# Two products of no use, not eight, ahead of layer 2's second pair of turns, and the last two tiles taken one by one by VectorE

## Chip, cores and metric

One Trainium2 chip, one core. The metric is the device time of one execution in microseconds, the median of several executions.

## What is computed

Two blocks of a vision tower on 32 images with 25 patches of 192 channels each, 800 tokens in all. The last step, which the change touches at its end, is a normalisation of a residual sum:

```python
h = layernorm(h + L0_attn(h))     # layer 0: linear attention
h = layernorm(h + L0_ffn(h))      # layer 1: top-2 of 8 experts
h = layernorm(h + L1_attn(h))     # layer 2: softmax attention, 12 heads, two sets
h = layernorm(h + L1_ffn(h))      # layer 3: attention with experts' low-rank adapters

def layernorm(x, eps=1e-5):
    m = mean(x); v = var(x)       # over the 192 channels
    return (x - m) / sqrt(v + eps)
```

All of it is fp32.

## The kernel before

The kernel is written by hand, one instruction stream for each engine, with semaphores between them. The order of the calls in each engine's block is the order of its work, and no scheduler changes it. The 800 tokens are 8 tiles of 100 (`TT` = 8, `GT` = 100), handled in 4 pairs (`PAIRS` = 4). Token rows lie in `x_tok` (normalised) and `h_tok` (sums), one tile per column block.

**From layer 1 to layer 2.** The experts' rows come back by DMA. VectorE sums them into `h_tok`, measures each pair in `stats_of` (bn_stats, bn_aggr, then variance plus epsilon into `veps`), GpSimd takes `rstd = veps ^ -0.5` in `rsqrt`, and VectorE normalises in `normalized` (line 1691). It does this for pairs 0 and 1, then for pairs 2 and 3. TensorE turns each normalised tile to channels in `to_channels` (lines 676 and 677). ScalarE copies half of the tokens (4 tiles) out as `xpb` and `xpa` and casts them to `x_hi` and `xt_hi`; GpSimd takes what is left over as `x_lo` and `xt_lo` in `low_parts` (lines 611 and 613). GpSimd's own order is written so:

```python
            rsqrt(1, range(3))
            low_parts(0)
            rsqrt(1, range(3, 4))
            place_values(0, 0, 0, 16)
            low_parts(1)
            place_values(0, 1, 0, 16)
```

On TensorE the value products (line 924) follow the turns, and then the six q/k jobs of the first half, five products each (lines 936, 937, 938, 941 and 942); the last two of a job's products read `x_lo` and `xt_lo`, and line 940 waits for them in the first job of either half. The other four tiles' turns stand between the first jobs. `keep_busy` (line 670) issues products of the identity with a piece of the weights whose result nobody reads; an fp32 product leaves two records in the trace.

**The end.** For the last four tiles TensorE runs `turn`, `times_v` (line 979) and `project` (lines 991 and 992) per tile. `project` writes two tiles side by side into one PSUM bank (`SUM_BANK`), ScalarE's `o_out` brings it its input. `row_sums` on VectorE (line 1656) adds the residual for a pair, `stats_of` measures it, `rsqrt(3)` on GpSimd makes `rstd` and `shift_back = -mean * rstd`, `normalized_late` on ScalarE (line 1372) writes the two output tiles, and SP sends each with a DMA of its own after a wait on `x_ready`.

Of the kernel before, what the change touches and what calls it, by code (L numbers as in the profile page):

```python
# [20 lines left out]
ALU = mybir.AluOpType  # L21
# [8 lines left out]
C = 192  # L30
# [58 lines left out]
def build(nc, io):  # L89
    with ExitStack() as ctx:  # L90
# [3 lines left out]
        def sem(name):  # L94
            return ctx.enter_context(nc.semaphore(name))
# [186 lines left out]
        centred, wp_gated, wp_gates = sem("centred"), sem("wp_gated"), sem("wp_gates")  # L282
        centre_ready, shift_back_ready = sem("centre_ready"), sem("shift_back_ready")
        veps_ready, rstd_ready = sem("veps_ready"), sem("rstd_ready")
        x_ready = sem("x_ready")
        dve_chain = sem("dve_chain")
        x_cast, x_split, x_twice = sem("x_cast"), sem("x_split"), sem("x_twice")
        logits_ready, logits_read = sem("logits_ready"), sem("logits_read")
# [148 lines left out]
        @block.sync  # L437
        def _(sp):
            def load(dst, src, s):
                sp.dma_start(dst, src).then_inc(s, 16)  # L440
                return 16

            for k in range(KCH):
                load(pat[:, k, :], io["pat"][128 * k:128 * k + 128, :], patch_in[k])
                if k == 1:
                    load(pos_t[:, :, :], io["pos_t"].rearrange("p (s n) -> p s n", s=2), pos_in)
            load(w0a[:, :], io["w0a"], w0_in)
            load(w0b[:, :], io["w0b"], w0_in)
            load(consts[:, :], io["consts"], const_in)

            load(moec[:, :], io["moec"], moec_in)

            def load_block(j, e):

                if j >= WBUF:
                    sp.wait_ge(ys_done, j - WBUF + 1)
                load(weights(j), io["wt"][e], w_in[j % WBUF])

            for j in range(4):
                load_block(j, j)  # L460
            load(w1a[:, :], io["w1a"], wlate_in)
            load(w1b[:, :], io["w1b"], wlate_in)
            sp.wait_ge(conv_done, 2)
            load_block(4, 4)
            load_block(5, 5)
            for p in range(PAIRS):
                t0, t1 = 2 * p, min(2 * p + 2, TT)
                sp.wait_ge(x_ready, t1)
                n = rows(t0)
                load(io["x_rows"][GT * t0:GT * t1, :].rearrange("(t p) c -> p t c", p=n), x_tok[0:n, t0:t1, :], rows_out)  # L470
            sp.wait_ge(proj_ready, TT)
            for j in range(6, E):
                load_block(j, j)
            sp.wait_ge(expert_ready, 1)
            for j in range(E, NBLK):
                e = sp.value_load(blk_expert[0:1, j - E:j - E + 1], min_val=0, max_val=E - 1)
                load_block(j, e)

            for b in range(YBUF):
                sp.wait_ge(scattered[b], 16 * len(range(b, NBLK, YBUF)))  # L480
            for p in range(PAIRS):
                t0, t1 = 2 * p, min(2 * p + 2, TT)
                n = rows(t0)
                for k in range(TOPK):
                    r0 = T * k + GT * t0
                    load(y2[0:n, t0:t1, k, :], io["y_rows"][r0:r0 + n * (t1 - t0), :].rearrange("(t p) c -> p t c", p=n), y2_in[p])

            for t in range(TT):
                sp.wait_ge(x_ready, 3 * TT + t + 1)
                load(io["out"][GT * t:GT * t + GT, :], x_tok[0:rows(t), t, :], out_sent)  # L490
            sp.wait_ge(out_sent, 16 * TT)

# [2 lines left out]
        def _(pool):  # L495
# [160 lines left out]
            rsqrt(2, range(2, 4))  # L656
            place_values(1, 0, 0, 16)
            place_values(1, 1, 0, 16)
            rsqrt(3)

        PREP = 12

# [2 lines left out]
        def _(pe):  # L665
            def keep_busy(bank, n, width=128):


                for _ in range(n):
                    pe.matmul(ps[:, bank, 0:width], ident, w1a[:, 0:width] if width > 128 else ident, start=True, stop=True)  # L670
# [312 lines left out]
            def project(u, wa, wb):  # L983

                pe.wait_ge(o1_done, u + 1)
                if u % 2 == 0:
                    wait(pe, summed, PAIRS + u // 2)
                t = u % G
                cols = slice(GT * t, GT * t + GT)
                out = ps[0:GT, SUM_BANK, (t % 2) * C:(t % 2) * C + C]  # L990
                pe.matmul(out, oa[:, cols], wa, start=True, stop=False)  # L991
                pe.matmul(out, ob[:, cols], wb, start=False, stop=True).then_inc(rows_ready, 1)  # L992

# [40 lines left out]
            to_channels(2, 0)  # L1034
            to_channels(2, 1)
            pe.wait_ge(summed, 2)
            keep_busy(3, 4, 384)
            to_channels(2, 2)
            to_channels(2, 3)
            keep_busy(3, 1, 384)  # L1040
# [176 lines left out]
        def _(act):  # L1217
# [150 lines left out]
            def normalized_late(layer, p):  # L1368

                act.wait_ge(shift_back_ready, PAIRS * (layer - 1) + p + 1)  # L1370
                for t in (2 * p, 2 * p + 1):
                    act.activation(x_tok[0:GT, t, :], h_tok[0:GT, t, :], ACT.Identity, bias=shift_back[0:GT, t:t + 1], scale=rstd[0:GT, t:t + 1]).then_inc(x_ready, 1)
# [145 lines left out]
            p1T_out(15)  # L1518
            o_out(14)
            normalized_late(3, 0)  # L1520
            normalized_late(3, 1)
            o_out(15)
            normalized_late(3, 2)
            normalized_late(3, 3)


        @block.vector
        def _(dve):
# [130 lines left out]
            def stats_of(layer, pair, res=None):  # L1659

                t0, t1 = 2 * pair, min(2 * pair + 2, TT)
                n = rows(t0)

                if layer == 1:
                    dve.wait_ge(y2_in[pair], 16 * TOPK)
                    for t in range(t0, t1):
                        ins = dve.scalar_tensor_tensor(h_tok[0:n, t, :], y2[0:n, t, 0, :], pick_at[0:n, 1, t:t + 1], res[0:n, t, :], ALU.mult, ALU.add)
                    ins.then_inc(y2_half, 1)
                    dve.wait_ge(y2_half, pair + 1)
                    for t in range(t0, t1):  # L1670
                        ins = dve.scalar_tensor_tensor(h_tok[0:n, t, :], y2[0:n, t, 1, :], pick_at[0:n, 1, TT + t:TT + t + 1], h_tok[0:n, t, :], ALU.mult, ALU.add)  # L1671
                    ins.then_inc(summed, 1)
                elif layer == 0:
                    dve.wait_ge(proj_ready, t1)
                if layer:
                    dve.wait_ge(summed, PAIRS * (layer - 1) + pair + 1)
                for t in range(t0, t1):
                    ins = dve.bn_stats(stats[0:n, t, :], sum_of(t) if layer == 0 else h_tok[0:n, t, :])  # L1678
                link(ins)
                for t in range(t0, t1):  # L1680
                    ins = dve.bn_aggr(mv[0:n, t, :], stats[0:n, t, :])
                link(ins)
                if layer != 1:
                    dve.tensor_scalar(neg_mean[:, t0:t1], mv[:, t0:t1, 0], -1.0, None, ALU.mult)
                dve.tensor_scalar(veps[:, t0:t1], mv[:, t0:t1, 1], EPS, None, ALU.add).then_inc(veps_ready, 1)  # L1685

            def normalized(layer, pair):
                dve.wait_ge(rstd_ready, PAIRS * layer + pair + 1)
# [298 lines left out]
            stats_of(3, 1)  # L1987
            row_sums(3, 2)
            stats_of(3, 2)
            row_sums(3, 3)  # L1990
            stats_of(3, 3)


# [111 lines left out]
```

## Time and profile before

| | |
|---|---|
| median of 3 runs | 285.16 us (285.12, 285.16, 286.58) |
| the profiled execution | 287.04 us, its span 285.2 us |
| TensorE (PE) | busy 263.5 us, 92% of the span |
| VectorE (DVE) | 157.4 us, 55% |
| ScalarE (ACT) | 130.1 us, 46% |
| GpSimd (POOL) | 130.3 us, 46% |
| granted TensorE clock, mean | 0.979 of full |
| chain of work that ended last | TensorE 70%, VectorE 17%, ScalarE 4%, DMA 3%, GpSimd 2% |

The span is the time from the first to the last instruction of the profiled execution; its own time has 1.84 us more around it. Busy shares are averages over stages that differ. The chain names, at each moment, the work that the end of the program waited for. A granted clock of 1.00 is TensorE's upper level (2.4 GHz), 0.50 its lower one (1.2 GHz).

### The profile page before, as it was taken

How to read it: one execution, taken by the hardware profiler on the slowest of the kernel's cores; microseconds unless marked ns; L12 is line 12 of the kernel's file. 1: busy time of each engine (PE TensorE's matmuls, PEld its weight loads, DVE VectorE, ACT ScalarE, POOL GpSimd, SP SyncE). 2: the span in 40 equal slices, each digit the busy share in tenths (PEclk: the TensorE clock that was granted, in tenths of full speed). 3: DMA queues.
4: the chain of work that ended last, by engine and by line, in shares of the span. 5: the costliest groups of instructions: out<-in, count | busy, mean ns of one | idle time of the engine just before them, and what ended most of it. 6: DMA issues, size and time to landing. Idle time of an engine off the chain costs nothing.

```text
span 285.2 us, 6806 instructions
## 1 busy us (share of the span) xinstructions
PE 263.5 (92%) x2641; PEld 221.6 (78%) x2641; DVE 157.4 (55%) x472; ACT 130.1 (46%) x362; POOL 130.3 (46%) x197
## 2 busy tenths in 40 slices
PE   8989998968999999999999959999999999999990
PEld 8968678734999999999999627986877766767880
DVE  4776886896312332213320079349889845871872
ACT  5567868312433244422444004786545263234452
POOL 8762210314457565876432314878656125201631
PEclk9998999997999999999999999999999999999996
DMA  7999970052288999999300240000000000000012
GB/s 231 382 433 418 255 290 11 19 193 84 57 308 317 305 343 345 336 337 305 158 18 28 59 144 0 0 2 2 2 7 0 3 0 2 2 0 2 2 31 57
DMA packets 10010, 39.16 MB, mean 137 GB/s; under 512 B 1490, under 2 KB 5330, under 8 KB 7187
## 3 DMA queue, kind: packets, MB, share of 16 engines
q1 hardware_dynamic: 8059, 34.80, 34.3%
q0 software_dynamic: 1920, 3.93, 5.0%
q8 instruction: 21, 0.34, 0.5%
q14 instruction: 10, 0.08, 0.1%
HBM read 35.54 MB, written 3.19 MB: 136 GB/s over the span
## 4 chain that ended last, share of the span: by engine, by line
PE 70%; DVE 17%; ACT 4%; DMA 3%; issue 3%; POOL 2%; ACTq 0%; SPq 0%; DVEq 0%; POOLq 0%
PE ps L899 14%; PE ps L877 10%; PE ps L887 5%; PE ps L924 5%; PE ps L1016 4%; PE ps L979 4%; PE ps L954 3%; PE ps L786 2%; PE ps L991 2%; PE ps L686 2%; DVE st L1874 2%; PE ps L670 2%; PE ps L992 1%; DVE stats L1678 1%; DVE s L1866 1%
## 5 line engine op out<-in xcount | busy, mean ns | idle before, releaser
L626 POOL COPY v_bd<-v_f 32x192 f32<-32x192 f32 x64 | 22.3, 348 | 29.8 <-issue 24.4
L1339 ACT ACTIVATE hid<-ps,w1t 128x128 f32<-128x128 f32 x72 | 19.9, 375 | 35.1 <-PE ps L888 31.5
L670 PE MATMUL ps<-w1a,consts 128*128 128x384 f32 (+1 forms) x84 | 31.2, 507 | 1.8 <-DVE h_tok L1671 1.8
L547 POOL TENSOR_TENSOR rstd<-veps,neg_half 128x2 f32<-128x2 f32 x16 | 11.2, 700 | 47.1 <-DVE veps L1685 47.0
L577 POOL DMA_INDIRECT y_rows<-ys,to_row x20 | 19.8, 988 | 25.6 <-DVE ys L1827 23.2
L571 POOL DMA_INDIRECT xs<-x_rows,from_row x20 | 19.6, 980 | 22.2 <-PE ps L865 11.1
L1814 DVE COPY xga<-ps 128x128 f32<-128x128 f32 x20 | 5.8, 292 | 40.2 <-PE ps L865 40.0
L899 PE MATMUL ps<-w1t,hid 128*128 128x192 f32 x144 | 24.6, 326 | 0.0
L670 PEld LDWEIGHTS ps<-w1a,consts 128*128 128x128 f32 x84 | 15.7, 199 | 10.6 <-DVE h_tok L1671 2.4
L899 PEld LDWEIGHTS ps<-w1t,hid 128*128 128x128 f32 x144 | 23.3, 190 | 0.0
L1859 DVE TENSOR_REDUCE st<-ps 128x24 f32<-128x600 f32 (+1 forms) x16 | 9.9, 621 | 18.6 <-PE ps L954 18.5
L877 PE MATMUL ps<-xga,w1t 128*128 128x128 f32 x144 | 18.7, 280 | 0.5 <-DVE xga L1814 0.5
L979 PEld LDWEIGHTS ps<-p1T,v_bd 128*64 128x64 f32 x384 | 16.1, 137 | 3.7 <-issue 2.6
L877 PEld LDWEIGHTS ps<-xga,w1t 128*128 128x128 f32 x144 | 17.3, 191 | 1.4 <-issue 0.7
L979 PE MATMUL ps<-p1T,v_bd 128*64 128x25 f32 x384 | 17.8, 221 | 0.0
L954 PE MATMUL ps<-k_bd,qT 64*32 64x100 f32 (+1 forms) x640 | 12.0, 245 | 0.6 <-DVE s L1866 0.6
L954 PEld LDWEIGHTS ps<-k_bd,qT 64*32 64x32 f32 (+1 forms) x640 | 7.9, 104 | 5.4 <-issue 3.5
L1409 ACT ACTIVATE e<-s 128x600 f32<-128x600 f32 (+1 forms) x16 | 9.3, 581 | 6.0 <-DVE s L1866 3.9
L634 POOL TENSOR_TENSOR e<-e,st 128x600 f32<-128x600 f32 x8 | 9.6, 1201 | 5.0 <-DVE st L1877 4.8
L1219 ACT ACTIVATE p1T<-ps 128x384 f32<-128x384 f32 x16 | 7.8, 489 | 8.3 <-PE ps L966 8.0
L1816 DVE COPY xgb<-ps 64x128 f32<-64x128 f32 x40 | 11.1, 278 | 0.6
L1827 DVE TENSOR_TENSOR ys<-ps,w1t 128x192 f32<-128x192 f32 x12 | 4.3, 358 | 12.8 <-PE ps L899 12.8
(298 smaller groups left out, 691.4 us busy)
## 6 DMA issues: line engine op xcount, KB each, us to landing
w1t<-in_wt SPq DMA_DIRECT2D x12, 1256.0 KB, 9.6
w1t_mid<-in_wt SPq DMA_DIRECT2D x3, 1256.0 KB, 9.9
w1t_top<-in_wt SPq DMA_DIRECT2D x3, 1256.0 KB, 10.8
pat<-in_pat SPq DMA_DIRECT2D x6, 496.0 KB, 6.0
w1t_low<-in_wt SPq DMA_DIRECT2D x2, 1256.0 KB, 8.7
w1a<-in_w1a SPq DMA_DIRECT2D x1, 1322.0 KB
y<-y_rows SPq DMA_DIRECT2D x8, 150.0 KB
w1b<-in_w1b SPq DMA_DIRECT2D x1, 835.2 KB
```

The lines of the kernel that those rows point to most:

```text
L571: pool.indirect_dma_start(xs[:, b, :], None, io["x_rows"], bass.IndirectOffsetOnAxis(from_row[:, j:j + 1], 0)).then_inc(gathered[b], 16)
L577: pool.indirect_dma_start(io["y_rows"], bass.IndirectOffsetOnAxis(to_row[:, j:j + 1], 0), ys[:, b, :], None).then_inc(scattered[b], 16)
L626: pool.tensor_copy(dst, src).then_inc(v_placed, 1)
L670: pe.matmul(ps[:, bank, 0:width], ident, w1a[:, 0:width] if width > 128 else ident, start=True, stop=True)
L877: mm = pe.matmul(hidden_out(j, k), w[:, 128 * k:128 * k + 128], xga[:, j % 2, :], start=(opens and k % HALF_HC == 0), stop=not opens, skip ...
L887: pe.matmul(hidden_out(j, k), w[0:CB, tail], xgb[0:CB, j % 2, :], start=(opens and k == 0), stop=not opens, skip_group_check=True)
L899: mm = pe.matmul(ps[:, Y_BANK[j % 2], 0:C], hid[:, j % 2, 128 * k:128 * k + 128], w[:, OUT_AT + C * k:OUT_AT + C * k + C], start=(k == 0), ...
L924: mm = pe.matmul(values_out(g), padded(x, g), w, start=(k == 0 and g % 2 == 0), stop=(k == len(terms) - 1), skip_group_check=True)
L954: mm = pe.matmul(ps[32 * i:32 * i + 32, first + bank, GT * stack:GT * stack + heads * N], qT[row:row + n, stack, g // 4, at:at + 32], k_bd ...
L979: mm = pe.matmul(ps[rr:rr + 64, OUT_BANK, at:at + N], v_bd[:, IG * (u % G) + i, b, :], p1T[:, u % 2, b, 32 * i:32 * i + N], start=True, st ...
L1016: return pe.matmul(ps[:, FF_BANKS[k], 0:HALF], w[:, FF_COLS[k]:FF_COLS[k] + 128], images(x, n), start=start, stop=stop)
L1339: ins = act.activation(hid[:, j % 2, 128 * k:128 * k + 128], hidden_out(j, k), ACT.Relu, bias=weights(j)[:, B1_AT + k:B1_AT + k + 1])
```

## The change

The second group of useless products, ahead of the turns of tiles 2 and 3 in layer 2, has one product in place of four, so two records in place of eight. In layer 3 the first three pairs are handled as before. Tiles 6 and 7 are summed, measured and normalised one at a time by VectorE: `last_tile` and `last_normalized` are new, tile 7's product goes to PSUM bank 6, GpSimd makes their `rstd` one column at a time without a `shift_back`, and their stores wait on a semaphore of their own, `x_last`. ScalarE takes `o_out(15)` ahead of the second pair's normalisation and no longer has the last pair's.

```diff
--- before.py
+++ after.py
@@ -282,7 +282,7 @@
         centred, wp_gated, wp_gates = sem("centred"), sem("wp_gated"), sem("wp_gates")
         centre_ready, shift_back_ready = sem("centre_ready"), sem("shift_back_ready")
         veps_ready, rstd_ready = sem("veps_ready"), sem("rstd_ready")
-        x_ready = sem("x_ready")
+        x_ready, x_last = sem("x_ready"), sem("x_last")
         dve_chain = sem("dve_chain")
         x_cast, x_split, x_twice = sem("x_cast"), sem("x_split"), sem("x_twice")
         logits_ready, logits_read = sem("logits_ready"), sem("logits_read")
@@ -486,7 +486,10 @@
                     load(y2[0:n, t0:t1, k, :], io["y_rows"][r0:r0 + n * (t1 - t0), :].rearrange("(t p) c -> p t c", p=n), y2_in[p])
 
             for t in range(TT):
-                sp.wait_ge(x_ready, 3 * TT + t + 1)
+                if t < TT - 2:
+                    sp.wait_ge(x_ready, 3 * TT + t + 1)
+                else:
+                    sp.wait_ge(x_last, t - TT + 3)
                 load(io["out"][GT * t:GT * t + GT, :], x_tok[0:rows(t), t, :], out_sent)
             sp.wait_ge(out_sent, 16 * TT)
 
@@ -656,7 +659,12 @@
             rsqrt(2, range(2, 4))
             place_values(1, 0, 0, 16)
             place_values(1, 1, 0, 16)
-            rsqrt(3)
+            rsqrt(3, range(3))
+            for t in (TT - 2, TT - 1):
+                at = 4 * PAIRS + t - TT + 2
+                pool.wait_ge(veps_ready, at)
+                pool.tensor_tensor(rstd[:, t:t + 1], veps[:, t:t + 1], neg_half[:, t:t + 1], ALU.pow).then_inc(rstd_ready, 1)
+                pool.wait_ge(rstd_ready, at)
 
         PREP = 12
 
@@ -987,7 +995,7 @@
                     wait(pe, summed, PAIRS + u // 2)
                 t = u % G
                 cols = slice(GT * t, GT * t + GT)
-                out = ps[0:GT, SUM_BANK, (t % 2) * C:(t % 2) * C + C]
+                out = ps[0:GT, 6, 0:C] if u == 2 * G - 1 else ps[0:GT, SUM_BANK, (t % 2) * C:(t % 2) * C + C]
                 pe.matmul(out, oa[:, cols], wa, start=True, stop=False)
                 pe.matmul(out, ob[:, cols], wb, start=False, stop=True).then_inc(rows_ready, 1)
 
@@ -1034,7 +1042,7 @@
             to_channels(2, 0)
             to_channels(2, 1)
             pe.wait_ge(summed, 2)
-            keep_busy(3, 4, 384)
+            keep_busy(3, 1, 384)
             to_channels(2, 2)
             to_channels(2, 3)
             keep_busy(3, 1, 384)
@@ -1518,10 +1526,9 @@
             p1T_out(15)
             o_out(14)
             normalized_late(3, 0)
+            o_out(15)
             normalized_late(3, 1)
-            o_out(15)
             normalized_late(3, 2)
-            normalized_late(3, 3)
 
 
         @block.vector
@@ -1683,6 +1690,23 @@
                 if layer != 1:
                     dve.tensor_scalar(neg_mean[:, t0:t1], mv[:, t0:t1, 0], -1.0, None, ALU.mult)
                 dve.tensor_scalar(veps[:, t0:t1], mv[:, t0:t1, 1], EPS, None, ALU.add).then_inc(veps_ready, 1)
+
+            def last_tile(t):
+
+                at = 3 * PAIRS + t - TT + 2
+                src = ps[0:GT, 6 if t == TT - 1 else SUM_BANK, 0:C]
+                dve.wait_ge(rows_ready, TT + t + 1)
+                dve.tensor_tensor(h_tok[0:GT, t, :], src, x_tok[0:GT, t, :], ALU.add).then_inc(summed, 1)
+                dve.wait_ge(summed, at)
+                link(dve.bn_stats(stats[0:GT, t, :], h_tok[0:GT, t, :]))
+                link(dve.bn_aggr(mv[0:GT, t, :], stats[0:GT, t, :]))
+                dve.tensor_scalar(veps[:, t:t + 1], mv[:, t:t + 1, 1], EPS, None, ALU.add).then_inc(veps_ready, 1)
+
+            def last_normalized(t):
+
+                dve.wait_ge(rstd_ready, 4 * PAIRS + t - TT + 2)
+                dve.tensor_scalar(x_tok[0:GT, t, :], h_tok[0:GT, t, :], mv[0:GT, t, 0:1], rstd[0:GT, t:t + 1],
+                                  ALU.subtract, ALU.mult).then_inc(x_last, 1)
 
             def normalized(layer, pair):
                 dve.wait_ge(rstd_ready, PAIRS * layer + pair + 1)
@@ -1987,8 +2011,10 @@
             stats_of(3, 1)
             row_sums(3, 2)
             stats_of(3, 2)
-            row_sums(3, 3)
-            stats_of(3, 3)
+            last_tile(TT - 2)
+            last_tile(TT - 1)
+            last_normalized(TT - 2)
+            last_normalized(TT - 1)
 
 
 def kernel(**inputs):
```

VectorE at the end of the program, before:

```order
L1656 TENSOR_TENSOR h_tok<-ps,x_tok 100x384
L1678 BN_STATS stats<-h_tok 100x6 x2
L1681 BN_AGGR mv<-stats 100x2 x2
L1684 TENSOR_SCALAR neg_mean<-mv 128x2
L1685 TENSOR_SCALAR veps<-mv 128x2
L90 UNCONDITIONAL_BRANCH
```

and with the change:

```order
L1699 TENSOR_TENSOR h_tok<-ps,x_tok 100x192
L1701 BN_STATS stats<-h_tok 100x6
L1702 BN_AGGR mv<-stats 100x2
L1703 TENSOR_SCALAR veps<-mv 128x1
L1699 TENSOR_TENSOR h_tok<-ps,x_tok 100x192
L1701 BN_STATS stats<-h_tok 100x6
L1702 BN_AGGR mv<-stats 100x2
L1703 TENSOR_SCALAR veps<-mv 128x1
L1708 TENSOR_SCALAR x_tok<-h_tok,mv,rstd 100x192 x2
L90 UNCONDITIONAL_BRANCH
```

One sum of two tiles has become two chains of four instructions, and the two normalisations stand behind both.

ScalarE at the end, before (`oa` and `ob` are `o_out`'s):

```order
L1219 ACTIVATE oa<-ps 128x100
L1219 ACTIVATE ob<-ps 64x100
L1372 ACTIVATE x_tok<-h_tok,shift_back,rstd 100x192 x4
L1219 ACTIVATE oa<-ps 128x100
L1219 ACTIVATE ob<-ps 64x100
L1372 ACTIVATE x_tok<-h_tok,shift_back,rstd 100x192 x4
L90 UNCONDITIONAL_BRANCH
```

and with the change:

```order
L1227 ACTIVATE oa<-ps 128x100
L1227 ACTIVATE ob<-ps 64x100
L1380 ACTIVATE x_tok<-h_tok,shift_back,rstd 100x192 x2
L1227 ACTIVATE oa<-ps 128x100
L1227 ACTIVATE ob<-ps 64x100
L1380 ACTIVATE x_tok<-h_tok,shift_back,rstd 100x192 x4
L90 UNCONDITIONAL_BRANCH
```

The last `oa` and `ob` stand behind two normalisations in place of four, and the last two of all are gone.

## Rows read from the trace of the kernel before

**Rows 1.** Chain of waits, in order of time: start us, us, what
```profile
171.57 2.61 PE ps L670 x8
```

**Rows 2.** Timeline, 171 to 175: start us, us, engine, line, operation, tiles, shapes
```profile
171.43 0.67 DVE L1691 TENSOR_SCALAR x_tok<-h_tok,mv,rstd 100x192 f32<-100x192 f32 x2 [0.31 <-POOL rstd L547]
...
174.56 0.51 ACT L1219 ACTIVATE xpb<-ps 64x400 f32<-64x400 f32 x1 [18.06 <-PE ps L677]
```

**Rows 3.** Timeline, 277 to 282; in brackets the idle time before and its releaser
```profile
277.11 0.49 PE L992 MATMUL ps<-w1b,ob 65*100 65x192 f32 x2
...
277.38 0.16 DVE L1685 TENSOR_SCALAR veps<-mv 128x2 f32<-128x2 f32 x1
...
277.69 0.25 PEld L991 LDWEIGHTS ps<-w1a,oa 128*100 128x100 f32 x2 [0.41 <-ACT ob L1219]
...
278.62 0.56 DVE L1656 TENSOR_TENSOR h_tok<-ps,x_tok 100x384 f32<-100x384 f32 x1 [1.08 <-PE ps L992]
...
280.23 0.16 DVE L1685 TENSOR_SCALAR veps<-mv 128x2 f32<-128x2 f32 x1
...
280.53 0.69 POOL L547 TENSOR_TENSOR rstd<-veps,neg_half 128x2 f32<-128x2 f32 x1 [1.89 <-DVE veps L1685]
...
281.53 0.98 ACT L1372 ACTIVATE x_tok<-h_tok,shift_back,rstd 100x192 f32<-100x192 f32 x2 [1.86 <-POOL shift_back L550]
```

**Rows 4.** Timeline of GpSimd (POOL), 174 to 188
```profile
174.82 0.72 POOL L547 TENSOR_TENSOR rstd<-veps,neg_half 128x2 f32<-128x2 f32 x1 [3.43 <-DVE veps L1685]
...
176.23 0.96 POOL L611 TENSOR_TENSOR x_lo<-xpa,x_hi 128x400 fp32r<-128x400 f32 x1 [0.69 <-ACT x_hi L1219]
...
177.15 0.95 POOL L613 TENSOR_TENSOR xt_lo<-xpb,xt_hi 64x400 fp32r<-64x400 f32 x1
...
178.18 0.69 POOL L547 TENSOR_TENSOR rstd<-veps,neg_half 128x2 f32<-128x2 f32 x1
...
179.09 6.43 POOL L626 COPY v_bd<-v_f 32x192 f32<-32x192 f32 x16 [0.21 <-ACT v_f L1219]
...
185.60 0.96 POOL L611 TENSOR_TENSOR x_lo<-xpa,x_hi 128x400 fp32r<-128x400 f32 x1
...
186.51 0.95 POOL L613 TENSOR_TENSOR xt_lo<-xpb,xt_hi 64x400 fp32r<-64x400 f32 x1
```

**Rows 5.** Timeline of TensorE: line 941 of two q/k jobs
```profile
178.79 0.34 PE L941 MATMUL ps<-x_lo,wqk_hi 128*128 128x400 f32 x1
...
187.70 0.34 PE L941 MATMUL ps<-x_lo,wqk_hi 128*128 128x400 f32 x1
```

**Rows 6.** VectorE's instructions: by form (busy us, mean ns); line 1691 (ns min/median/max)
```profile
L1678 DVE BATCH_NORM_STATS2 stats<-h_tok 100x6 f32<-100x192 f32 x24 | 7.4, 352 | 0.3
...
L1681 DVE BATCH_NORM_AGGREGATE mv<-stats 100x2 f32<-100x6 f32 x24 | 3.0, 166 | 0.4
...
L1691 DVE TENSOR_SCALAR x_tok<-h_tok,mv,rstd x8: 368/378/1056, 170.5 to 179.2; 100x192 f32<-100x192 f32 x8
...
L1827 DVE TENSOR_TENSOR ys<-ps,w1t 128x192 f32<-128x192 f32 x12 | 4.3, 358 | 12.8 <-PE ps L899 12.8
```

**Rows 7.** Timeline, 170 to 179: VectorE's normalisations beside GpSimd
```profile
170.46 0.66 DVE L1691 TENSOR_SCALAR x_tok<-h_tok,mv,rstd 100x192 f32<-100x192 f32 x2
...
170.70 0.69 POOL L547 TENSOR_TENSOR rstd<-veps,neg_half 128x2 f32<-128x2 f32 x1 [1.81 <-DVE veps L1685]
...
177.16 1.35 DVE L1691 TENSOR_SCALAR x_tok<-h_tok,mv,rstd 100x192 f32<-100x192 f32 x2
```

**Rows 8.** Busy time by stretch of 5 us, then granted clock, DMA share, GB/s
```profile
20.00:25.00 5.00, 4.83 (x19) 3.77 (x18) 4.23 (x11) 2.96 (x9) 2.82 (x3) 0.66 1.01 417
...
60.00:65.00 5.00, 2.19 (x22) 1.21 (x21) 4.53 (x9) 0.40 (x3) 0.00 (x0) 1.00 0.76 276
...
65.00:70.00 5.00, 4.56 (x10) 2.23 (x10) 3.39 (x18) 1.46 (x2) 2.54 (x3) 0.66 0.11 32
...
165.00:170.00 5.00, 2.97 (x9) 1.44 (x8) 4.48 (x15) 0.00 (x0) 0.76 (x1) 1.00 0.57 165
```

## Prediction

> **What bounds the kernel now.** I read the chain of waits first. Most of it is TensorE's, and the pieces in order of time say where. Two places bear on this change. From 171.57 to 174.18 the chain runs through eight records of line 670 [rows 1], which are the four useless products ahead of the second pair of turns (each product leaves two records, so one costs 2.61 / 4 = 0.65 us). Nothing needs their output. The data that the turns behind them need is there earlier: the two normalisations of that pair start at 171.43 and take 0.67, so they end at 172.10 [rows 2]. ScalarE's copy of the turned half starts only at 174.56 [rows 2], after the turns. So here TensorE holds up real work with work of no use.
>
> The second place is the end, where TensorE is done and a single-file chain remains: sum on VectorE at 278.62, statistics, `veps` at 280.23, GpSimd's power at 280.53, two ScalarE normalisations from 281.53 that end at 282.51 [rows 3], then the last stores. From 278.62 to 282.51 is 3.89 us, each engine working on a pair of tiles while the next one waits.
>
> **Part 1: six records fewer on TensorE.** At the turns the saving is 3 x 0.65 = 1.96 us. The remaining product ends at 171.57 + 0.65 = 172.22, after the normalisations at 172.10, so no new wait opens there. ScalarE's copy moves from 174.56 to about 172.6, and the value products and the following copies move with it.
>
> What is late next is GpSimd. Its queue is in order, and it takes the reciprocal root of the third pair of tiles before it makes the low parts `x_lo` and `xt_lo` of the first half. That root runs from 174.82 to 175.54 and waits for VectorE's statistics [rows 4], which do not depend on TensorE, so it does not move. Today `x_lo` starts at 176.23 because it waited 0.69 for ScalarE [rows 4]; that wait would end 1.96 earlier, at 174.27, while the root is not yet begun. So `x_lo` starts at 175.54 + 0.08 = 175.62 and moves by 0.61, not 1.96. `xt_lo` then ends at 175.62 + 0.92 + 0.95 = 177.49 (0.92 from start to start, 0.95 its own). The first q/k job's fourth product (line 941), which needs both, starts at 178.79 today [rows 5]. It can now start at 177.55, so 1.24 us are left of 1.96, and TensorE waits about 0.7 us ahead of it.
>
> The same queue takes a second cut. After `xt_lo` come the fourth root (0.69, from 177.57, ends 178.26) and the sixteen value copies, today from 179.09 [rows 4], of which 0.21 was a wait for ScalarE that goes. They start at 178.34, 0.75 earlier, and take 6.43 as before. The second `x_lo` and `xt_lo` follow: today 185.60 and 186.51 to 187.46 [rows 4], then 186.71. Line 941 of the second half's first job starts at 187.70 today [rows 5], 0.19 after GpSimd would have allowed it; it now starts at 186.76. **That is 0.94 us saved**, and I take it as 0.95. Behind this point TensorE, VectorE and ScalarE wait for one another and for no transfer, so I let the shift run to the end unchanged. Bounds: 1.96 if none of GpSimd's order matters; 0 below, if some other wait has the same end; 0.6 to 1.25 is where the two cuts leave it. The clock, a possible loss, is a rival below.
>
> **Part 2: the end, tile by tile.** The product of tile 6 ends at 277.11 + 0.49 = 277.60 [rows 3]; VectorE is free at 277.38 + 0.16 = 277.54. So it need not wait for tile 7 until 278.62: it starts on tile 6 at 277.64. One tile costs four instructions. The sum of 192 columns out of PSUM has its nearest row in the 0.358 us of `ys` of the same width [rows 6]; one statistics instruction is 0.352, one aggregation 0.166 [rows 6], `veps` 0.16 [rows 3]; with about 0.03 between dependent ones that is 277.64 + 0.36 + 0.03 + 0.35 + 0.03 + 0.17 + 0.03 = 278.61 for the start of `veps`, and tile 7 can follow 0.08 later, at 278.69. Its product ends before 278.62 already today, so VectorE is the later one. Tile 7's `veps` ends at 278.69 + 0.97 + 0.16 = 279.82. GpSimd starts 0.14 later (280.23 + 0.16 to 280.53 [rows 3]), at 279.96. Its power on one column is in no row: for two it is 0.69 [rows 3], and halving it gives 0.35; I take 0.6, near the row, as I do not know how much of it is fixed. Then 0.04 and a normalisation of 0.378 on VectorE [rows 6]: 280.56 + 0.04 + 0.38 = 280.98. Today the last normalisation ends at 282.51, so **1.5 us are saved** (1.75 with the half power, 1.45 with the whole). Of these, 0.57 is `veps` that ends at 279.82 instead of 280.39, 0.09 the shorter power, 0.27 the missing `shift_back` with its handover (0.31 from power to normalisation, then 0.04), and 0.60 one normalisation behind it instead of two. Tile 6's own power and normalisation (279.75 to 280.13) lie beside tile 7's statistics and power.
>
> Edits that I cost at nothing: bank 6 for tile 7's product, whose cover is that nothing else uses the bank by then; `o_out(15)` ahead of the second pair's normalisation on ScalarE. Today TensorE's last weight load waits 0.41 for it at 277.69 [rows 3]; moved, that product ends up to 0.2 us earlier, but VectorE comes to it only at 278.69. If VectorE were faster than I think, this 0.2 would count. ScalarE's second and third pairs move back by up to 0.9 us and end near 279.7, ahead of tile 6; their stores are sent before it, and SP's count of waits is the same.
>
> At tile 6 an old row speaks of two engines at once. When a VectorE normalisation started at 177.16, 0.01 after GpSimd's subtraction, the pair took 1.35 instead of 0.66, and the longest single one 1056 ns against 378; when it started first, at 170.46, GpSimd's power from 170.70 still took 0.69 [rows 7, 6]. Here VectorE starts at 279.75, GpSimd at 279.96, as in the harmless case. The Trainium skill ("SBUF — State Buffer", Who interferes with whom) says that whichever of the two starts first holds the shared port pair and the other is fully blocked. By that rule the power would wait from 279.96 to 280.13 and the gain would be 0.17 smaller; the trace agrees at 177.16 and shows no such block at 170.46.
>
> **Sum.** The profiled execution took 287.04 us, 1.84 more than its span of 285.2. Minus 0.95 and 1.5 it is 284.6, the span 282.75. The median of the three runs is 285.16, 1.9 below the profiled one's time; I take the same 2.45 from it: **282.7 us**.
>
> **The rivals.**
> A. GpSimd's order does not bind and all 1.96 arrive: 281.7. For it: each GpSimd cut is under 1 us. Against it: the root's start is tied to VectorE by row. 7%.
> B. Part 1 gives nothing, another wait ends in the same place: 283.7. 5%.
> C. The single-tile instructions cost what pairs cost. A pair's chain today takes 278.62 to 280.39, 1.77 us [rows 3]; twice that from 277.64 ends at 281.18, and with 0.14 + 0.69 + 0.04 + 0.38 the end is 282.4, a gain of 0.1: 284.1. Against it: the means of single records in rows 6. 4%.
> D. The power gets in first and blocks tile 6's normalisation (as at 177.16): tile 7's starts 0.38 later, 283.1. 3%.
> E. The clock falls. It stood at full (2.4 GHz) through 165 to 170 with TensorE busy for 2.97 of 5 us [rows 8], and the removed products are work that kept it busy just behind. It fell to 1.2 GHz twice elsewhere: the stretches 20 to 25 and 65 to 70 have a mean of 0.66, so (1 - 0.66) / 0.5 x 5 = 3.4 us each at half, the second after a stretch with only 2.19 of 5 us busy [rows 8]. One such fall in the q/k jobs costs 3.4 / 2 = 1.7 us: 284.4. 8%. The Trainium skill ("TensorE: Matmul & The Clock Gate", The HAM clock gate) says that the throttled clock is the default, that activity releases it and idling brings it back; it speaks against this change.
> F. **Slower than before:** the clock falls at the shortened stretch, near 173, and stays down through the value products and both halves' q/k jobs, where the chain is nearly all TensorE. Twice the fall of rows 8, 6.8 us at half, costs 3.4; with the first half's scores also doubled, some 8 us, it costs 4: 286.7. It decides from 2.45 x 2 = 4.9 us at half clock on. Against it: after the change TensorE is still busy most of 171 to 177. 4%.
> That the change doesn't do what it says can be left out: the order of both engines shows it.
>
> **Numbers.** The forecast has 69%, with its own range of 282.0 to 283.5 (start 0.6 to 1.25; end 1.1 with D's block to 1.9 with the half power and a little of ScalarE's 0.2). The range that leaves out A, most of E, and F runs from 281.8 to 284.2. A measurement of this kernel can tell about 0.5%, 1.4 us, from no change. Below 283.7 lie the forecast, A, D and half of B: 82%. Within 0.5% lie C, E and the rest of B: 14%. Above: F, 4%.
>
> **What would show it.** Right: two records of the useless product at 171.4; the first `x_lo` directly behind the third root, and TensorE waiting for `xt_lo` both in the first and the seventh job; everything from 190 on earlier by 0.9 to 1.0; a last `x_tok` about 3.4 us after tile 6's product instead of 4.9. Wrong: `x_lo` before the root, a granted clock under 1 between 170 and 190, a power of one column far from 0.6, or a shift that changes between 190 and 275.

## The result and the profile after

The changed kernel takes 285.13 us (median of 20 runs, 283.63 to 285.83), the kernel before 285.75 us in the same comparison (20 runs, 285.12 to 287.49). The ratio is 0.9961, with an interval of 0.9943 to 0.9979: about 1.1 us faster, a difference that exists but lies within the 0.5% set as the bound of "no change". The forecast was 2.45 us. Its 282.7 us started from a three-run median of 285.16, which lay at the low end of the scatter of this kernel; taken from 285.75 it would have been 283.3. Either way the measured time lies above the forecast range. What has to be explained is 1.1 (interval 0.6 to 1.6; the two medians alone differ by 0.62) against 2.45.

The profiled execution took 284.4 us, its span is 282.6 us, the mean granted clock 0.988 (before: 287.04, 285.2 and 0.979). These spans cannot be subtracted. Ahead of the first changed instruction both programs are the same, yet the first normalisation of layer 1 starts at 170.46 before and at 169.15 after, and over the ten profiles of this study that start lies anywhere from 168.55 to 172.61. So I count everything from that start, called t0 below. From there to the end, stretches that two kernels have in common repeat to about 0.05 us between their profiles, and the change is worth 114.74 - 113.45 = **1.29 us**.

The start of layer 2 in the changed kernel, timeline 169 to 187 (start us, us, engine, line, operation, tiles, shapes, and in brackets the idle time before and its releaser):

```profile
169.15 0.66 DVE L1715 TENSOR_SCALAR x_tok<-h_tok,mv,rstd 100x192 f32<-100x192 f32 x2
...
170.09 0.83 PE L678 MATMUL ps<-w1a,consts 128*128 128x384 f32 x2
...
171.31 0.51 ACT L1227 ACTIVATE xpb<-ps 64x400 f32<-64x400 f32 x1 [16.11 <-PE ps L685]
...
173.51 0.72 POOL L550 TENSOR_TENSOR rstd<-veps,neg_half 128x2 f32<-128x2 f32 x1 [3.43 <-DVE veps L1692]
...
174.05 1.45 DVE L1678 SCALAR_TENSOR_TENSOR h_tok<-y,pick_at,h_tok 100x192 f32<-100x192 f32 x2
...
174.31 0.97 POOL L614 TENSOR_TENSOR x_lo<-xpa,x_hi 128x400 fp32r<-128x400 f32 x1
...
175.24 1.07 POOL L616 TENSOR_TENSOR xt_lo<-xpb,xt_hi 64x400 fp32r<-64x400 f32 x1
...
176.36 0.45 PE L949 MATMUL ps<-x_lo,wqk_hi 128*128 128x400 f32 x1 [0.65 <-POOL xt_lo L616]
176.47 0.17 DVE L1692 TENSOR_SCALAR veps<-mv 128x2 f32<-128x2 f32 x1
...
176.54 0.66 DVE L1715 TENSOR_SCALAR x_tok<-h_tok,mv,rstd 100x192 f32<-100x192 f32 x2
...
176.78 0.69 POOL L550 TENSOR_TENSOR rstd<-veps,neg_half 128x2 f32<-128x2 f32 x1 [0.47 <-DVE veps L1692]
...
177.54 6.38 POOL L629 COPY v_bd<-v_f 32x192 f32<-32x192 f32 x16
...
184.00 0.96 POOL L614 TENSOR_TENSOR x_lo<-xpa,x_hi 128x400 fp32r<-128x400 f32 x1
...
184.92 0.96 POOL L616 TENSOR_TENSOR xt_lo<-xpb,xt_hi 64x400 fp32r<-64x400 f32 x1
...
185.93 0.45 PE L949 MATMUL ps<-x_lo,wqk_hi 128*128 128x400 f32 x1 [0.24 <-POOL xt_lo L616]
```

One useless product (two records, 0.83 with the first record's slower start) stands where four stood [rows 1], and ScalarE's copy starts 2.16 after t0 instead of 4.10 [rows 2]. All 1.94 us arrive there. Then they are used up: `x_lo` starts directly behind the third root, 5.16 after t0 (before 5.77 [rows 4]). The pair of sums at 174.05, VectorE's second sum of the fourth pair, overlaps it and takes 1.45. In the kernel before, every such pair took 0.75. The same sums and the `veps` behind them in the kernel before, timeline 175 to 178:

```profile
175.37 0.75 DVE L1671 SCALAR_TENSOR_TENSOR h_tok<-y,pick_at,h_tok 100x192 f32<-100x192 f32 x2
...
177.09 0.17 DVE L1685 TENSOR_SCALAR veps<-mv 128x2 f32<-128x2 f32 x1
```

The collision isn't new, it has moved. Before, `xt_lo` lay on the third pair's normalisation (1.35 for 0.66 [rows 7]); at 176.54 that one takes 0.66 again, and in both kernels it ends 8.05 after t0. But the fourth pair's `veps`, which GpSimd waits for, stood ahead of the old collision and stands behind the new one.

Line 949, which was line 941 [rows 5], starts 7.21 after t0 in the first job (before 8.33, so 1.12 are left) and 16.78 after t0 in the seventh (before 17.24, so 0.46 are left).

VectorE's two kinds of sums of the experts' rows, four records of each, from 170 to 178 (ns min/median/max, first and last start):

```profile
L1674 DVE SCALAR_TENSOR_TENSOR h_tok<-y,pick_at,x_tok x4: 411/412/413, 170.7 to 173.6; 100x192 f32<-100x192 f32 x4
L1678 DVE SCALAR_TENSOR_TENSOR h_tok<-y,pick_at,h_tok x4: 414/419/1111, 171.5 to 174.4; 100x192 f32<-100x192 f32 x4
```

Three of the four second sums take 0.42 and one takes 1.11 us: the single one that lies on `x_lo`.

The end of the changed kernel, timeline 275 to 280:

```profile
275.42 0.49 PE L1000 MATMUL ps<-w1b,ob 65*100 65x192 f32 x2
...
275.94 0.36 DVE L1699 TENSOR_TENSOR h_tok<-ps,x_tok 100x192 f32<-100x192 f32 x1
...
277.02 0.35 DVE L1699 TENSOR_TENSOR h_tok<-ps,x_tok 100x192 f32<-100x192 f32 x1
...
278.01 0.15 DVE L1703 TENSOR_SCALAR veps<-mv 128x1 f32<-128x1 f32 x1
278.08 0.37 DVE L1708 TENSOR_SCALAR x_tok<-h_tok,mv,rstd 100x192 f32<-100x192 f32 x1
278.31 0.56 POOL L666 TENSOR_TENSOR rstd<-veps,neg_half 128x1 f32<-128x1 f32 x1 [0.52 <-DVE veps L1703]
278.90 0.38 DVE L1708 TENSOR_SCALAR x_tok<-h_tok,mv,rstd 100x192 f32<-100x192 f32 x1 [0.45 <-POOL rstd L666]
```

Tile 6's product ends at 275.91, the last normalisation at 279.28: 3.37 later, where it was 4.91 (277.60 to 282.51 [rows 3]). That is 1.54 us. But what matters is where the program ends. Each engine has closing instructions of its own, all on line 90; the one called `DRAIN` stands behind the engine's last work (duration in ns, start in us). Those of the kernel before, then of the changed one:

```profile
L90 POOLq DRAIN  x1: 3333/3333/3333, 281.7 to 281.7; - x1
L90 SPq COMPARE_BRANCH  x1: 33/33/33, 284.3 to 284.3; - x1
...
L90 SPq EVENT_SEMAPHORE  x1: 17/17/17, 285.2 to 285.2; - x1
```

```profile
L90 POOLq DRAIN  x1: 3333/3333/3333, 279.1 to 279.1; - x1
L90 SPq COMPARE_BRANCH  x1: 33/33/33, 281.0 to 281.0; - x1
...
L90 SPq EVENT_SEMAPHORE  x1: 17/17/17, 282.6 to 282.6; - x1
```

SP goes on when its last store has landed (its branch at 284.3, now 281.0), and then waits: 0.7 us before, 1.4 us now, as a line of SP's own waits says (us in total, number, longest; before, then after):

```profile
SPq L90 <- PEq L90: 0.7, 1, 0.7
```

```profile
SPq L90 <- PEq L90: 1.4, 1, 1.4
```

The view puts this wait down to TensorE's queue, whose drain had ended over 4 us before the wait began. The one that is really late is GpSimd: its drain takes 3.33 us and ends at 285.0 before and at 282.4 now, 0.2 ahead of the end of the span. So the end follows GpSimd's last instruction, and that one moved from 3.89 to 2.96 after tile 6's product: 0.93, not 1.54.

The granted clock (busy time by stretch of the changed kernel: length; busy us of TensorE, its weight loads, VectorE, ScalarE and GpSimd; clock; DMA share; GB/s):

```profile
20.00:25.00 5.00, 4.28 (x38) 3.62 (x38) 3.84 (x11) 3.61 (x12) 2.35 (x3) 1.00 1.02 419
60.00:65.00 5.00, 2.19 (x20) 1.29 (x20) 4.50 (x14) 1.55 (x3) 0.00 (x0) 0.92 0.74 271
65.00:70.00 5.00, 4.11 (x13) 2.15 (x12) 3.04 (x14) 0.17 (x1) 3.52 (x4) 0.74 0.16 47
165.00:275.00 110.00, 104.22 (x1414) 80.26 (x1414) 79.90 (x216) 54.17 (x132) 50.55 (x100) 1.00 0.03 7
```

It stands at full, 2.4 GHz, from 165 on, past TensorE's last product, which ends at 276.56 (the stretch from 277 to 279 still shows 1.00). The fall at 20 to 25 [rows 8] is missing this time, ahead of every changed instruction. Whether that is part of why the two spans differ by 2.6 is not shown: over the ten profiles t0 does not follow this fall. The kernel `n2` below has it (0.66) and its t0 is 169.81; `pool_late` doesn't (1.00) and has the latest, 172.61.

### The profile page after: what moved, and what is told of

The parts are those of the page before. It is cut to its first block, busy times and chain, and to the rows that moved or that the text cites. A ratio compares the mean times of both kernels' runs of the same rounds, so it can differ in the third digit from the quotient of the medians.

```text
span 282.6 us, 6796 instructions
## 1 busy us (share of the span) xinstructions
PE 260.1 (92%) x2635; PEld 218.5 (77%) x2635; DVE 158.8 (56%) x475; ACT 129.2 (46%) x360; POOL 130.7 (46%) x197
## 4 chain that ended last, share of the span: by engine, by line
PE 66%; DVE 20%; POOL 3%; DMA 3%; issue 3%; ACT 3%; SPq 0%; POOLq 0%; DVEq 0%
PE ps L907 14%; PE ps L885 10%; PE ps L895 5%; PE ps L987 5%; PE ps L1024 4%; PE ps L932 3%; PE ps L962 3%; PE ps L999 2%; PE ps L794 2%; POOL v_bd L629 2%; PE ps L694 2%; PE ps L1000 2%; PE ps L974 1%; DVE st L1898 1%; DVE h_tok L1678 1%
## 5 line engine op out<-in xcount | busy, mean ns | idle before, releaser
L550 POOL TENSOR_TENSOR rstd<-veps,neg_half 128x2 f32<-128x2 f32 x15 | 10.5, 702 | 45.6 <-DVE veps L1692 45.5
L678 PE MATMUL ps<-w1a,consts 128*128 128x384 f32 (+1 forms) x78 | 29.3, 508 | 1.8 <-DVE h_tok L1678 1.8
L678 PEld LDWEIGHTS ps<-w1a,consts 128*128 128x128 f32 x78 | 14.5, 199 | 9.7 <-DVE h_tok L1678 2.4
L987 PEld LDWEIGHTS ps<-p1T,v_bd 128*64 128x64 f32 x384 | 16.1, 137 | 3.7 <-issue 2.6
L1385 ACT ACTIVATE k_bd<-ps,consts 128x400 f32<-128x400 f32 x20 | 10.4, 595 | 2.8 <-PE ps L950 2.7
```

The lines of the kernel that those rows point to most:

```text
L550: pool.tensor_tensor(rstd[:, ts], veps[:, ts], neg_half[:, ts], ALU.pow).then_inc(rstd_ready, 1)
L987: mm = pe.matmul(ps[rr:rr + 64, OUT_BANK, at:at + N], v_bd[:, IG * (u % G) + i, b, :], p1T[:, u % 2, b, 32 * i:32 * i + N], start=True, st ...
```

## The experiments

My theory after the comparison: 0.4 us come from the start, the rest having been lost on GpSimd's order and on the slowed sum, and 0.9 from the end, where GpSimd's close binds in place of the last stores. The first four kernels share their runs of the kernel before (286.08 us, median of 32), the last four theirs (286.39, median of 11). The table counts from t0, in us; "1st" and "2nd `x_lo`" are starts, "GpSimd" is the end of its last instruction, "norm." that of the last normalisation, both from the end of tile 6's product, and the last column is from t0 to the end of the span against the kernel before.

| kernel | 1st `x_lo` | 2nd `x_lo` | job 1 | job 7 | tile 6's product ends | norm. | GpSimd | span end after norm. | change |
|---|---|---|---|---|---|---|---|---|---|
| before | 5.77 | 15.14 | 8.33 | 17.24 | 107.14 | 4.91 | 3.89 | 2.69 | |
| after | 5.16 | 14.85 | 7.21 | 16.78 | 106.76 | 3.37 | 2.96 | 3.32 | -1.29 |
| start_only | 5.17 | 14.86 | 7.22 | 16.79 | 106.75 | 4.91 | 3.89 | 2.69 | -0.39 |
| end_only | 5.78 | 15.15 | 8.33 | 17.23 | 107.13 | 3.37 | 2.96 | 3.34 | -0.90 |
| pool_late | 5.78 | 15.15 | 8.35 | 17.22 | 107.09 | 4.91 | 4.66 | 3.39 | +0.65 |
| act_root | 5.16 | 14.86 | 7.23 | 16.79 | 107.41 | 3.25 | 1.04 | 2.27 | -1.81 |
| n2 | 5.17 | 14.85 | 7.23 | 16.78 | 106.76 | 3.38 | 2.97 | 3.35 | -1.25 |
| memset_lo | 5.14 | 14.14 | 6.66 | 15.69 | 105.56 | 4.91 | 3.90 | 2.69 | -1.58 |
| split12 | 5.16 | 13.52 | 7.23 | 16.42 | 106.31 | 3.38 | 2.97 | 3.31 | -1.74 |
| root_split | 5.17 | 13.49 | 7.23 | 16.40 | 106.93 | 3.26 | 1.05 | 2.34 | -2.21 |

"Job 1" and "job 7" are the starts of the fourth product (line 941 of the kernel before), the first that needs `x_lo` and `xt_lo`.

### start_only: the start alone

```diff
-            keep_busy(3, 4, 384)
+            keep_busy(3, 1, 384)
```

> The kernel before with one useless product in place of four at the second pair of turns, nothing else. Theory 1 (found in the trace of the changed kernel): GpSimd's x_lo starts right behind the third root and now lies on VectorE's second sum of pair 3, each blocks the other, so from the start of pair 0's normalisation to line 941 of the seventh q/k job only about 0.45 us are saved (before 17.24, now 16.8), and the time falls by about 0.4 us. Rival (the forecast): no blocking, 0.94 us saved there (16.3) and 0.95 us in the time.

Measured: 285.0 us, ratio 0.9979 (0.9957 to 1.0001). The interval alone could not tell 0.4 from nothing. The positions can: the start is that of the changed kernel to 0.01, tile 6's product ends 0.39 earlier, and from there to the end nothing differs from before. **The start is worth 0.39 us.**

### end_only: the end alone

In the changed kernel:

```diff
-            keep_busy(3, 1, 384)
+            keep_busy(3, 4, 384)
```

> The changed kernel with the four useless products back, so only the end differs from before. Theory 1: the program ends when GpSimd has closed, 3.7 us after the end of its last instruction (before 281.49 to 285.2, changed kernel 278.87 to 282.6), so the gain is that of GpSimd's last instruction, 0.9 us, while the last normalisation ends 1.5 us earlier; from the last normalisation's end to the end of the span 3.3 us (before 2.7). Rival (the forecast): the last store sets the end, 1.5 us in the time and 2.7 us from the last normalisation to the end.

Measured: 284.94 us, ratio 0.9971 (0.9943 to 0.9999), and 0.90 us in the positions, with a last normalisation 1.54 earlier after tile 6's product. The two parts add up: 0.39 + 0.90 = 1.29.

### pool_late: one power more on GpSimd that nobody reads

In the kernel before:

```diff
             rsqrt(3)
+            pool.tensor_tensor(veps[:, TT - 2:TT], rstd[:, TT - 2:TT], neg_half[:, TT - 2:TT], ALU.pow).then_inc(vbd_zero, 1)
```

> The kernel before with one more power on two columns as GpSimd's last instruction; nobody reads it. Theory 1: GpSimd's last instruction ends 0.75 us later and so does the span: last normalisation to end 3.45 us in place of 2.7, time +0.75. Rival (the stores set the end; SP waited 0.7 us for another engine after its last store landed): no change in the time, last normalisation to end 2.7.

Measured: 287.22 us, ratio 1.0023 (0.9999 to 1.0048), which alone doesn't exclude nothing; +0.65 us in the positions. The timeline of this kernel, 283 to 285, and its closing lines:

```profile
283.40 0.19 POOL L550 TENSOR_TENSOR shift_back<-neg_mean,rstd 128x2 f32<-128x2 f32 x1
283.63 0.98 ACT L1373 ACTIVATE x_tok<-h_tok,shift_back,rstd 100x192 f32<-100x192 f32 x2 [1.86 <-POOL shift_back L550]
283.67 0.69 POOL L660 TENSOR_TENSOR veps<-rstd,neg_half 128x2 f32<-128x2 f32 x1
```

```profile
L90 POOLq DRAIN  x1: 4083/4083/4083, 283.6 to 283.6; - x1
...
L90 SPq EVENT_SEMAPHORE  x1: 17/17/17, 287.9 to 287.9; - x1
```

The extra power runs beside ScalarE's last two normalisations, which end 4.91 after tile 6's product as before; no store waits for it. It ends 0.77 later than GpSimd's last instruction did, and the span ends 0.65 later. If the last stores had set the end, it would have cost nothing. The drain now shows 4.08 us because it begins while the power still runs; from the power's end at 284.36 it is again 3.33.

### act_root: ScalarE takes the last two roots

In the changed kernel: GpSimd's two powers go; ScalarE loads its table behind the exponentials of the last tile and takes the roots behind its last pair of normalisations; VectorE takes the reciprocal and multiplies by it.

```diff
-            for t in (TT - 2, TT - 1):
-                at = 4 * PAIRS + t - TT + 2
-                pool.wait_ge(veps_ready, at)
-                pool.tensor_tensor(rstd[:, t:t + 1], veps[:, t:t + 1], neg_half[:, t:t + 1], ALU.pow).then_inc(rstd_ready, 1)
-                pool.wait_ge(rstd_ready, at)
...
+            act.activation(root_warm[:, :], neg_half[:, 0:1], ACT.Sqrt, scale=-2.0)
...
+            for t in (TT - 2, TT - 1):
+                act.wait_ge(veps_ready, 4 * PAIRS + t - TT + 2)
+                act.activation(rstd[:, t:t + 1], veps[:, t:t + 1], ACT.Sqrt).then_inc(rstd_ready, 1)
...
+                link(dve.reciprocal(neg_mean[:, t:t + 1], rstd[:, t:t + 1]))
```

> The changed kernel with the last two tiles' roots on ScalarE (square root, reciprocal on VectorE) and none on GpSimd; ScalarE loads its table behind the last exponential, where it idles about 0.6 us of the 1.3 to 1.5 needed, so TensorE is held up by about 0.8 us there. Theory 1: GpSimd's last instruction ends 2 us earlier and no longer sets the end; last normalisation to end falls from 3.3 to about 2.0 us; against the changed kernel -1.3 - 0.2 + 0.8, about -0.6 us, so -1.7 us against before. Rival (the stores set the end already): 2.7 to 3.3 us as it was, and the time of the changed kernel plus 0.6 us.

Measured: 283.79 us, ratio 0.9931 (0.9906 to 0.9956), 1.81 us in the positions. Its timeline, 270 to 282, its closing lines, and SP's wait:

```profile
270.09 1.28 ACT L1519 ACT_TABLE_LOAD   x1
...
272.00 1.08 PE L983 MATMUL ps<-p1T,v_bd 128*64 128x25 f32 x24 [0.60 <-ACT ob L1223]
...
278.82 0.20 POOL L554 TENSOR_TENSOR shift_back<-neg_mean,rstd 128x2 f32<-128x2 f32 x1
...
279.95 0.53 ACT L1531 ACTIVATE rstd<-veps 128x1 f32<-128x1 f32 x2
...
280.85 0.38 DVE L1709 TENSOR_SCALAR x_tok<-h_tok,mv,neg_mean 100x192 f32<-100x192 f32 x1
```

```profile
L90 POOLq DRAIN  x1: 3333/3333/3333, 279.2 to 279.2; - x1
...
L90 SPq COMPARE_BRANCH  x1: 33/33/33, 283.1 to 283.1; - x1
```

```profile
SPq L90 <- PEq L90: 0.2, 1, 0.2
```

GpSimd is now done at 279.02 and its drain, still 3.33, at 282.5, before SP's branch at 283.1. The end comes 2.27 us after the last normalisation, and SP's wait is down to 0.2. This is the other side of the same rule: **the span ends at the later of two times, 2.27 us after the last normalisation (2.34 in `root_split`) or 3.7 us after GpSimd's last instruction.** Before, 4.91 + 2.27 = 7.18 and 3.89 + 3.71 = 7.60; after, 3.37 + 2.27 = 5.64 and 2.96 + 3.73 = 6.69. The difference of the larger ones is 0.91, of the smaller ones 1.54. The price of this version is the table load of 1.28 us at 270.09: ScalarE's copies for tile 4 (`oa` and `ob`) come behind it, TensorE waits 0.60 for them at 272.00, and tile 6's product ends 0.65 later than in the changed kernel (107.41 against 106.76).

### n2: two useless products instead of one

In the changed kernel:

```diff
-            keep_busy(3, 1, 384)
+            keep_busy(3, 2, 384)
```

> The changed kernel with two useless products in place of one at the second pair of turns. If GpSimd's order sets the start of the first x_lo (behind the third root), this costs nothing: x_lo 5.16 us after the start of pair 0's normalisation, line 941 of the first job at 7.2 and of the seventh at 16.8, as with one product. Rival (the products themselves set the start): 0.65 us later, 7.85 for the first job.

One execution, 285.08 us. TensorE does 0.65 us more at the turns (line 678 shows 1.48 us and four records), and everything from `x_lo` on stands where it stood with one product: 5.17, 14.85, 7.23, 16.78, 106.76. So at the start TensorE is no longer what is late: the last of the three removed products brought nothing. The first, worth 0.65, is already enough for the 0.61 by which `x_lo` could move, so the second should have brought next to nothing too; that is a sum, and no run has three products.

### memset_lo: GpSimd writes and does not read

In start_only:

```diff
-                pool.tensor_tensor(tokens(x_lo, n), images(xpa, n), tokens(x_hi, n).bitcast(F32), ALU.subtract).then_inc(x_split, 1)
+                pool.memset(x_lo[:, HALF * n:T].bitcast(F32), 0.0).then_inc(x_split, 1)
...
-                pool.tensor_tensor(tokens(xt_lo[0:CB], n), images(xpb[0:CB], n), tokens(xt_hi[0:CB], n).bitcast(F32), ALU.subtract).then_inc(x_split, 1)
+                pool.memset(xt_lo[0:CB, HALF * n:T].bitcast(F32), 0.0).then_inc(x_split, 1)
```

The low parts of the q and k inputs are zero here, so layer 2's queries and keys lose them.

> start_only with GpSimd's four subtractions x_lo and xt_lo replaced by memsets to zero (they read nothing; the low parts of the q/k products are left out of the result). If it was GpSimd's reads that held VectorE's second sum of pair 3, the two instructions take 0.75 us again and not 1.45, pair 3's veps starts at 6.6 us from pair 0's normalisation and not 7.3, and the value copies start by the fourth root or the value tile. Rival (VectorE was held by something else, ScalarE's or TensorE's traffic at that place): 1.45 as in the changed kernel.

One execution, 285.34 us. Timeline of this kernel, 175 to 177:

```profile
175.24 0.75 DVE L1671 SCALAR_TENSOR_TENSOR h_tok<-y,pick_at,h_tok 100x192 f32<-100x192 f32 x2
...
175.48 0.77 POOL L611 MEMSET x_lo<- 128x800 f32 x1
...
176.19 0.76 POOL L613 MEMSET xt_lo<- 64x800 f32 x1
...
176.96 0.17 DVE L1685 TENSOR_SCALAR veps<-mv 128x2 f32<-128x2 f32 x1
```

GpSimd's instruction starts at the same place, 5.14 after t0, and overlaps the same sums, but the pair takes 0.75 again. So what slows the sum is that GpSimd's subtraction reads; that it runs and writes is not enough. The fourth pair's `veps` starts 6.62 after t0 (176.96) as before (6.63), not 7.32 (176.47) as in the changed kernel. This kernel is not a clean price of the collision, as GpSimd's two instructions are also shorter (0.77 and 0.76 for 0.97 and 1.07) and the values differ. Of its 1.58 us at tile 6's product, 0.39 come without the memsets (`start_only`); the other 1.19 are collision and shorter instructions together, more than the collision alone costs.

The Trainium skill ("SBUF — State Buffer", Who interferes with whom) says that a VectorE instruction with two SBUF inputs and a GpSimd instruction that reads SBUF get in each other's way, and one that only writes does not. The trace agrees: 1.45 us against the subtraction, 0.75 against the memset.

### split12: the second low parts before the last four value copies

In the changed kernel:

```diff
-            place_values(0, 0, 0, 16)
+            place_values(0, 0, 0, 12)
             low_parts(1)
+            place_values(0, 0, 12, 16)
```

> The changed kernel with GpSimd's second low parts moved ahead of the last four of the sixteen value copies. If the second cut (the copies hold back the second x_lo) is real, the seventh job's line 941 no longer waits and starts 1.1 us earlier than before, at 16.1 from pair 0's normalisation and not 16.8; if that reaches the end, the product of tile 6 ends at 106.1 to 106.4 and not 106.76. Rival: the copies are needed early or another wait ends at the same place, and nothing changes.

One execution, 284.01 us. Timeline of this kernel, 182 to 186:

```profile
182.72 0.95 POOL L614 TENSOR_TENSOR x_lo<-xpa,x_hi 128x400 fp32r<-128x400 f32 x1 [0.36 <-ACT x_hi L1228]
...
185.62 0.34 PE L950 MATMUL ps<-x_lo,wqk_hi 128*128 128x400 f32 x1
```

`x_lo` starts 13.52 after t0 instead of 14.85, and now GpSimd waits for ScalarE. Line 950 has no wait any more, and comes at 16.42 instead of 16.78; tile 6's product ends another 0.45 us earlier. The second cut was real. My 16.1 for line 950 was 0.3 too early: the three products of the same job run back to back in front of it, so TensorE's own order of work is what binds next.

### root_split: both repairs together

`act_root` with the edit of `split12`.

> act_root and split12 together. If both hold, from pair 0's normalisation to the end of the span 112.3 to 112.6 us (act_root 112.93, the changed kernel 113.45, before 114.74), so about 2.3 us less than before, a ratio near 0.992. If split12 does nothing, act_root's 112.9 and a ratio near 0.993.

Measured: 283.07 us (6 runs, 282.6 to 284.09), ratio 0.9893 (0.9865 to 0.9921): 3.1 us less than the kernel before (2.3 to 3.9). In the positions it is 2.21, nearly the sum of 1.81 and 0.45. That lies just under the interval; the positions count nothing ahead of t0, and what the rest is stays open. It is the fastest of all kernels here; in the positions it comes to within 0.24 us of the 2.45 that were forecast for the change itself.

## Why the prediction was wrong

**The start: the first cut was right, the second was not.** `x_lo` behind the third root was to start 175.62 - 170.46 = 5.16 after t0: it did. The first cut was to leave 1.24 us: 1.12 were left, the difference being `xt_lo`, 1.07 long and not 0.95. The second cut was to leave 0.94: 0.46 were left. The step that failed is "the fourth root (0.69, from 177.57)", that is, that this root's input would be there as early as before. Moved 0.61 forward, `x_lo` came to lie on VectorE's second sum for that very pair, and the pair of sums went from 0.75 to 1.45. That moved `veps` from 6.63 to 7.32 after t0, so that GpSimd, which had waited for nothing at this root, waited 0.47 for it. The root started 7.63 after t0 instead of 7.72, so the copies moved by 0.24 and the second `x_lo` by 0.29 instead of 0.75. Rows 7 showed such a collision (1.35 for 0.66), and I used them for the end only: I did not ask what `x_lo`'s new place would lie on. The shift "to the end unchanged" also lost a little: 0.46 at job 7 became 0.38 at tile 6's product, a loss not far above what positions repeat to. Against the taken 0.95, the start came to 0.39.

**The end: the chain to the last normalisation was right, the step from there to the end was not.** The single-tile sum took 0.35 to 0.36 (forecast 0.36), the statistics 0.36 and 0.18 (0.35 and 0.17), the power of one column 0.56 (0.6, between 0.35 and 0.69), the normalisation 0.37 to 0.38 (0.38). From tile 6's product to the last normalisation it was to be 280.98 - 277.60 = 3.38; it was 3.37. That it fits to 0.01 is in part luck: tile 7's `veps` came 0.04 later than forecast (2.10 after tile 6's product for 2.06), and the power, taken at 0.6 between two bounds, was 0.04 shorter. Rivals C and D are out by these rows: tile 6's normalisation at 278.08 and the power at 278.31 overlap, and neither is longer nor later (the power starts 0.15 behind `veps`, as before). The full block of the second one that the prediction quoted from the Trainium skill ("SBUF — State Buffer", Who interferes with whom) would have cost 0.14 here and is not in these rows. What failed is the sentence "then the last stores": I took 1.54 us at the last normalisation for 1.54 at the end. GpSimd's close ended later than the stores in the kernel before already, by 7.60 - 7.18 = 0.42, and moving its power up by only 0.93 made the gap 1.05. The trace of the kernel before had both clues, SP's wait of 0.7 us after its last store had landed and a GpSimd drain that ended 0.2 ahead of the end; I had followed the chain and not asked what the last engine waited for. Against the taken 1.5, the end came to 0.90.

**What cost nothing, as forecast:** bank 6, and `o_out(15)` ahead of the second pair's normalisation. Tile 7's product ended at 276.56 and VectorE came to it at 277.02. Tile 7's product does end 0.65 after tile 6's and no longer 0.98, and that is not used.

**The rivals.** A (all 1.96) is refuted by n2, for which a whole product more changed nothing. B (nothing from part 1) is nearest to what happened at the start: 0.39 is under the lower end of 0.6 that I had set for the forecast, and the mechanism in between was missing among the rivals. E and F, the clock, are out: it stood at 1.00 from 165 to 275, with TensorE waiting 0.65 and 0.24 in front of line 949. The argument that it had stood at full with 2.97 of 5 us busy [rows 8] held.

**The sum.** 0.39 + 0.90 = 1.29 us in the positions of one profile each; 1.1 in the comparison of 20 runs with 20, whose interval reaches from 0.6 to 1.6. The missing part of 2.45 is 0.56 at the start and 0.60 at the end. The lost 0.48 at job 7 can be followed in the trace. The fourth root was to start 7.11 after t0 and started at 7.63. The longer `xt_lo` alone would have put it at 7.24, 0.13 late; the wait for `veps` added 0.39. Of these 0.52 the second `x_lo` still shows 0.46, and 0.02 come behind it. A kernel that keeps GpSimd's reads at the same lengths but off VectorE's sum would show the price of the collision by itself; there is none here.

## What to carry to other kernels

When a transfer of work to an earlier time is costed, look at what the moved instruction will run beside, not only at what it waits for: a GpSimd subtraction moved by 0.6 us nearly doubled the pair of VectorE sums that GpSimd's next root waits for (0.75 to 1.45), and half of the gain expected there went back through it. At the end of a program, ask what the engine that waits for the stores waits for next; in this program GpSimd's last instruction has to be done about 1.4 us before the last normalisation ends (3.7 against 2.3 us to the end), or its close sets the time. And judge a change of 1 us by positions from a mark behind the noisy part, with one kernel for each part of it, since a median of three runs hides it.

## What was not expected of the hardware

- GpSimd's closing drain ends about 3.5 us after its last instruction, 3.33 of them its own, in nine of the ten kernels, however early that was (in `pool_late` it begins beside the last instruction, shows 4.08 and ends 3.33 behind it); VectorE's took 0.28 to 0.42, ScalarE's 0.23 to 1.01, TensorE's 0.94 to 1.05. Why it is so long the profile doesn't show.
- One VectorE sum of 100x192 with both inputs in SBUF took 1.11 us instead of 0.42 beside GpSimd's subtraction, and GpSimd's second subtraction 1.07 instead of 0.95; beside a memset nothing changed.
- GpSimd's power costs 0.56 us for one column and 0.69 for two, so most of it is fixed.
- The same code ahead of the change ended anywhere in 4.1 us (168.55 to 172.61) over ten profiles, more than anything that the change does. The granted clock fell at 20 to 25 in some (0.66 before, 1.00 after) and somewhere between 60 and 80 in all ten, but the latest start belongs to a profile without the first fall, so the cause of the scatter stays open.
